# Long convolution on eight cores: the taps of a channel in one interleaved transfer, bulk loads on ScalarE's queue

## The diff under test

A line of taps now holds both halves, column by column: 40 high taps, then 40 low ones. So a row on a partition is 3,840 elements instead of twice 1,920, and one transfer brings it, without the first and last column, which are zero; GpSimd clears the three tap buffers once in the first stage. The spreading operations read with a stride of 80 elements instead of 40. The loads of x and `x1` move from SyncE's queue to ScalarE's, `x1` in chunks of 4 channels instead of 8. The small taps get four buffers instead of two and are issued at another step, the corners of `ring_x` one step earlier, and the experts' weights are loaded in five parts.

```diff
-STEP = TR + KL + 1
+TALL = TR + KL + 1
+STEP = 2 * TALL
 LARGE_AT = TC * STEP + TR
 RUN = 3 * TC * STEP
-LINE = RUN + (TC - 1) * STEP + TR
+LINE = 4 * TC * STEP
+FILLED = slice(STEP, RUN - STEP)
...
 PLACES = 2
-SMALL_RING = 2
+SMALL_RING = 4
+SMALL_FIRST = 2
 RING = 3
 PER_LOAD = 4
 HALF_ROWS = ROWS // 2
-X1_CHUNK = 8
+X1_CHUNK = 4
...
 def load_taps(eng, lines, channel_buffers, c):
 
     (x_c, taps, small_taps, x_loaded, t_loaded, small_loaded) = channel_buffers
-    for half in range(2):
-        eng.dma_start(taps[c % RING][:, half, :], bass.AP(lines.tensor, lines.offset + (half * C + c) * LINE,
-                                                          [[STEP, TC], [1, TR], [1, RUN]])).then_inc(t_loaded[c % RING], 16)
+    eng.dma_start(taps[c % RING][:, FILLED], bass.AP(lines.tensor, lines.offset + c * LINE + FILLED.start,
+                                                     [[STEP, TC], [1, TR], [1, FILLED.stop - FILLED.start]])).then_inc(t_loaded[c % RING], 16)
 
...
-            sp.wait_ge(lines_stored, 48)
+            sp.wait_ge(lines_stored, 32)
+            sp.wait_ge(taps_cleared, RING)
             load_taps(sp, lines, channel_buffers, 0)
             load_small_taps(sp, small_lines, channel_buffers, 0)
             for n in range(1, PLACES):
                 load_pair(sp, x_tile, channel_buffers, n)
             for c in range(1, RING):
                 load_taps(sp, lines, channel_buffers, c)
-            for n in range(1, SMALL_RING):
+            for n in range(1, SMALL_FIRST):
                 load_small_taps(sp, small_lines, channel_buffers, n)
 
...
-                if n == LINES_STORED:
-                    act.wait_ge(hi_made, 1)
-                    act.dma_start(lines[0], line_hi[:]).then_inc(lines_stored, 16)
                 if n == LINES_STORED + 2:
                     act.wait_ge(lo_made, 1)
-                    act.dma_start(lines[1], line_lo[:]).then_inc(lines_stored, 16)
+                    act.dma_start(lines, line[:]).then_inc(lines_stored, 16)
                 if n == SMALL_STORED:
...
             pool.memset(tile_x[:], 0.0).then_inc(tiles_set, 1)
+            for t in taps_of_ring:
+                pool.memset(t[:], 0.0).then_inc(taps_cleared, 1)
...
-                dve.tensor_scalar(taps_of(line_hi, LARGE_AT, STEP, KL), wl[:], W_SCALE, None, ALU.mult).then_inc(hi_made, 1)
+                dve.tensor_scalar(taps_of(line, LARGE_AT, STEP, KL), wl[:], W_SCALE, None, ALU.mult).then_inc(hi_made, 1)
 
             def lines_low(dve):
                 dve.wait_ge(hi_made, 1)
-                dve.scalar_tensor_tensor(taps_of(line_lo, LARGE_AT, STEP, KL), wl[:], W_SCALE, taps_of(line_hi, LARGE_AT, STEP, KL),
+                dve.scalar_tensor_tensor(taps_of(line, LARGE_AT + TALL, STEP, KL), wl[:], W_SCALE, taps_of(line, LARGE_AT, STEP, KL),
                                          ALU.mult, ALU.subtract).then_inc(lo_made, 1)
 
...
-        PREPARE, MOVE, SPREAD, CONVOLVE, MOMENTS, VARIANCE, FINISH = 0, 1, 3, 4, 5, 6, 7
-
-        EXPERTS_LOADED, EXPERTS_HALVED = 20, 32
+        PREPARE, MOVE, X1_LOADED, SPREAD, CONVOLVE, MOMENTS, VARIANCE, FINISH = 0, 1, 2, 3, 4, 5, 6, 7
+
+        EXPERTS_LOADED, EXPERTS_HALVED = (17, 19, 21, 23, 25), 36
...
         def every_shift(c, half):
 
-            whole = taps[c % RING][:, half, :]
+            whole = taps[c % RING][:, half * TALL:]
             return bass.AP(whole.tensor, whole.offset, [list(whole.ap[0]), [TR, 5], [STEP, 3 * TC], [1, TR]])
...
-            def load_next(n):
-
-                if n + PLACES < PAIRS:
-                    sp.wait_ge(centred, n + 1)
-                    load_pair(sp, x_tile, channel_buffers, n + PLACES)
-
             def load_rest(c):
 
-                if c % X1_CHUNK == 0:
-                    n = c // X1_CHUNK
-                    sp.dma_start(x1[:, n * X1_CHUNK:(n + 1) * X1_CHUNK, :], x_own[n]).then_inc(x1_loaded[n % 2], 16)
-                if c == EXPERTS_LOADED:
-                    experts.load(sp)
+                if c in EXPERTS_LOADED:
+                    experts.load(sp, EXPERTS_LOADED.index(c))
                 if c in BIASES_PLACED:
                     place_biases(sp, bias_dram, rel_bias, placed, BIASES_PLACED.index(c))
 
             def load_next_small_taps(n):
 
-                if n + SMALL_RING < PAIRS:
-                    sp.wait_ge(conv_done, 2 * n + 2)
-                    load_small_taps(sp, small_lines, channel_buffers, n + SMALL_RING)
+                if n >= SMALL_FIRST:
+                    before(sp, conv_done, 2 * (n - SMALL_RING) + 2)
+                    load_small_taps(sp, small_lines, channel_buffers, n)
 
             for n, t in ((0, scale), (1, shift)):
                 sp.dma_start(t[:], (bn_scale, bn_shift)[n].rearrange("(o c) f -> o (c f)", o=1).broadcast_to([PIX, 2 * C])
                              .rearrange("p (c f) -> p c f", f=2)).then_inc(params_loaded, 16)
-            staggered(C, [(end_of_pair(lambda n: corners_moved(sp, n)), MOVE + 1), (first_of_pair(load_next), MOVE), (first_of_pair(lambda n: edges_moved(sp, n)), MOVE), (load_rest, MOMENTS),
-                          (end_of_pair(load_next_small_taps), MOMENTS)])
+            staggered(C, [(first_of_pair(load_next_small_taps), PREPARE), (end_of_pair(lambda n: corners_moved(sp, n)), MOVE),
+                          (first_of_pair(lambda n: edges_moved(sp, n)), MOVE), (load_rest, MOMENTS)])
...
+            def load_next(n):
+
+                if n + PLACES < PAIRS:
+                    act.wait_ge(centred, n + 1)
+                    load_pair(act, x_tile, channel_buffers, n + PLACES)
+
+            def load_x1(c):
+
+                if c % X1_CHUNK == 0:
+                    n = c // X1_CHUNK
+                    act.dma_start(x1[:, n * X1_CHUNK:(n + 1) * X1_CHUNK, :], x_own[n]).then_inc(x1_loaded[n % 2], 16)
+
...
-                act.wait_ge(t_loaded[c % RING], 32 * (c // RING + 1))
+                act.wait_ge(t_loaded[c % RING], 16 * (c // RING + 1))
...
-            staggered(C, [(first_of_pair(halves), PREPARE), (spread_high, SPREAD), (end_of_pair(finish), FINISH), (copy_large, CONVOLVE),
-                          (copy_small, CONVOLVE), (load_next_taps, SPREAD), (end_of_pair(deviation), VARIANCE)])
+            staggered(C, [(first_of_pair(halves), PREPARE), (first_of_pair(load_next), PREPARE), (spread_high, SPREAD), (end_of_pair(finish), FINISH),
+                          (copy_large, CONVOLVE), (copy_small, CONVOLVE), (load_next_taps, SPREAD), (load_x1, X1_LOADED),
+                          (end_of_pair(deviation), VARIANCE)])
...
-    def load(sp):
-        for e in range(EXPERTS):
+    def load(sp, e):
+        if e < EXPERTS:
             sp.dma_start(first[0:C, e * HID:(e + 1) * HID], w1[e]).then_inc(loaded, 16)
             sp.dma_start(second[:, e], w2[e].rearrange("(m p) c -> p m c", p=128)).then_inc(loaded, 16)
             sp.dma_start(bias2[:, e:e + 1], b2[e].rearrange("(n o) -> n o", o=1)).then_inc(loaded, 16)
+            return
         sp.dma_start(first[C:BIASED, :], b1.rearrange("(o e) n -> o (e n)", o=1).broadcast_to([2, EXPERTS * HID])).then_inc(loaded, 16)
         sp.dma_start(gate[0:C, :], gate_w).then_inc(loaded, 16)
...
```

More of the change, by code:

```diff
@@ L151, with load_pair @@
 SMALL_LOADS = 5
-def load_pair(sp, x_tile, channel_buffers, n):
+def load_pair(eng, x_tile, channel_buffers, n):
     (x_c, taps, small_taps, x_loaded, t_loaded, small_loaded) = channel_buffers
     first = 2 * n % PER_LOAD
-    sp.dma_start(x_c[:, n % PLACES], x_tile[2 * n // PER_LOAD, :, first:first + 2, :]).then_inc(x_loaded[n % PLACES], 16)
+    eng.dma_start(x_c[:, n % PLACES], x_tile[2 * n // PER_LOAD, :, first:first + 2, :]).then_inc(x_loaded[n % PLACES], 16)
 def norm_statistics(nc, x_tile, w_large, w_small, lines, small_lines, pix_mean, pix_rstd, tiles_set, tile_x, ident,
@@ L177, in norm_statistics @@
         ws = sb("p1_ws", [C // 2, 2, KS, KS])
-        line_hi = sb("p1_line_hi", [C, LINE], F16)
-        line_lo = sb("p1_line_lo", [C, LINE], F16)
+        line = sb("p1_line", [C, LINE], F16)
         small_line = sb("p1_small_line", [C // 2, EDGE_ROWS, SMALL_COLS, TR, 2, 2], F16)
@@ L195, in norm_statistics @@
         ffn, attention = (prepare(nc, ctx) for prepare in (prepare_ffn, prepare_attention))
+        taps_cleared, taps_of_ring = sem("p1_taps_cleared"), channel_buffers[1]
         block = ctx.enter_context(nc.Block())
@@ L252, in _ @@
             act.activation(pix_mean[:], total[:, 0:COLS], ACT.Copy, scale=1.0 / C).then_inc(mean_made, 1)
-            act.wait_ge(cleared, 3)
+            act.wait_ge(cleared, 2)
             act.activation(root[:], eps[:], ACT.Sqrt).then_inc(root_loaded, 1)
@@ L287, in _ @@
             dve.memset(total_sq[:], 0.0).then_inc(sums_cleared, 1)
-            for t in (line_hi, line_lo):
-                dve.memset(t[:], 0.0).then_inc(cleared, 1)
+            dve.memset(line[:], 0.0).then_inc(cleared, 1)
             dve.memset(eps[:], LNC_EPS).then_inc(cleared, 1)
```

(12 more changed lines are left out.)

## What the kernel has to compute

```python
def _dw_conv_bn(x, w, gamma, beta):
    y = jax.lax.conv_general_dilated(x, w, window_strides=(1, 1), padding=((p, p), (p, p)),
                                     feature_group_count=C)      # one kernel per channel
    mean = jnp.mean(y, axis=(0, 2, 3), keepdims=True)
    var = jnp.var(y, axis=(0, 2, 3), keepdims=True)
    return (y - mean) * jax.lax.rsqrt(var + EPS) * g + b

out = _dw_conv_bn(x, w_large, gamma_large, beta_large)      # 31 x 31
out = out + _dw_conv_bn(x, w_small, gamma_small, beta_small)  # 5 x 5
```

## The kernel as it stood

| | |
|---|---|
| time, median of 3 | 1685.42 us (1681.77 to 1690.01) |
| the profiled execution: time, span | 1684.87 us, 1683.1 us |
| spans of the 8 cores | 1659.2 to 1683.1 us |
| TensorE (PE) busy | 1467.5 us, 87% |
| VectorE (DVE), ScalarE (ACT), GpSimd (POOL) busy | 1246.7 us, 1046.5 us, 463.3 us |
| mean granted clock of TensorE, this core | 0.944 of full speed |
| ScalarE's DMA queue (q10) | 28038 packets, 95.50 MB, 25.6% of the span of 16 DMA engines |
| SyncE's DMA queue (q1) | 49756 packets, 106.37 MB, 26.6% |
| large taps: transfers | 186 from ScalarE, 480 KB each, median 9.0 us to landing |

### Its profile

How to read it: one execution, slowest core, us unless ns; L and a number is a source line. 1 busy time by engine, 2 the same in 40 slices (tenths; PEclk the granted TensorE clock), 3 DMA queues, 4 the chain that set the end, 5 groups by cost and what they waited for, 6 DMA issues and landing times. The chain is left out here.

```text
span 1683.1 us, 33594 instructions; the slowest of 8 cores (1659.2 to 1683.1 us)
## 1 busy us (share of the span) xinstructions
PE 1467.5 (87%) x12114; PEld 983.1 (58%) x12114; DVE 1246.7 (74%) x2647; ACT 1046.5 (62%) x1643; POOL 463.3 (28%) x612
## 2 busy tenths in 40 slices
PE   5857989799899899899986879977989886799998
PEld 2325667576666577667664535535666664466665
DVE  6865667577676577667646988978999995488888
ACT  3534555455555465555544648956888885688886
POOL 5000221212222122212226831102555554111110
PEclk9988999899999999999997989987999997599999
DMA  9998999999999999999960000000000000011212
GB/s 249 249 218 193 206 225 224 211 214 224 208 222 202 215 229 232 213 226 229 210 134 1 1 1 1 1 1 2 3 3 3 3 2 2 16 55 55 55 55 59
DMA packets 77958, 204.01 MB, mean 121 GB/s; under 512 B 17204, under 2 KB 36344, under 8 KB 77618
## 3 DMA queue, kind: packets, MB, share of 16 engines
q1 hardware_dynamic: 49756, 106.37, 26.6%
q10 hardware_dynamic: 28038, 95.50, 25.6%
HBM read 169.38 MB, written 4.89 MB: 104 GB/s over the span
## 5 line engine op out<-in xcount | busy, mean ns | idle before, releaser
L538 PE MATMUL p_large<-tile_x,p_matrices 128*128 128x240 f16 (+5 forms) x1440 | 430.6, 299 | 13.5 <-DVE p_matrices L684 13.5
L539 PE MATMUL p_large<-tile_x,p_matrices 128*128 128x240 f16 (+5 forms) x1440 | 430.4, 299 | 0.0
L540 PE MATMUL p_large<-tile_x,p_matrices 128*128 128x240 f16 (+5 forms) x1440 | 429.4, 298 | 0.0
L511 POOL TENSOR_TENSOR x<-x,p_small_part 128x336 f32<-128x336 f32 x47 | 43.1, 917 | 582.8 <-ACT p_small_part L648 582.8
L599 ACT ACTIVATE p_matrices<-taps 128x1920 f16<-128x1920 f16 x96 | 172.4, 1796 | 28.5 <-issue 28.5
L538 PEld LDWEIGHTS p_large<-tile_x,p_matrices 128*128 128x128 f16 x1440 | 147.0, 102 | 69.0 <-ACT p_matrices L599 14.2
L692 DVE BATCH_NORM_STATS2 p_part<-p_y 128x6 f32<-128x448 f32 x96 | 60.2, 627 | 170.6 <-PE p_means L578 89.1
L539 PEld LDWEIGHTS p_large<-tile_x,p_matrices 128*128 128x128 f16 x1440 | 142.3, 99 | 55.0 <-issue 3.9
L540 PEld LDWEIGHTS p_large<-tile_x,p_matrices 128*128 128x128 f16 x1440 | 142.4, 99 | 51.7 <-issue 5.0
L1790 POOL TENSOR_TENSOR a_p_lo<-a_p_f,a_p_hi 128x384 f16<-128x384 f32 x128 | 114.3, 914 | 120.3 <-ACT a_p_f L1641 119.6
L621 ACT ACTIVATE p_y<-p_large 128x336 f32<-128x336 f32 x96 | 42.4, 442 | 148.1 <-PE p_large L540 148.1
(11 more groups left out here) (354 smaller groups left out, 4019.0 us busy)
## 6 DMA issues: line engine op xcount, KB each, us to landing
taps<-lines ACTq DMA_DIRECT2D x186, 480.0 KB, 9.0
x_c<-in_x_tile SPq DMA_DIRECT2D x48, 448.0 KB, 9.0
p_ring_x<-tile_x SPq DMA_DIRECT2D x192, 83.5 KB
m_gates<-gates SPq DMA_DIRECT2D x16, 588.0 KB, 4.9
p_x_in<-in_x_tile SPq DMA_DIRECT2D x20, 448.0 KB, 8.3
x<-in_x_own SPq DMA_DIRECT2D x12, 672.0 KB, 10.4
p_ring_x<-tile_x SPq DMA_DIRECT2D x96, 75.5 KB
p_x_in<-in_x_tile SPq DMA_DIRECT2D x20, 336.0 KB, 9.8
```

Of the source, the lines that this page charges most:

```text
L538: pe.matmul(out, t_hi, hi, start=first, stop=False)
L539: pe.matmul(out, t_hi, lo, start=False, stop=False)
L540: return pe.matmul(out, t_lo, hi, start=False, stop=last)
```

## Measured

The kernel now needs 2.8% more time.

The changed kernel takes 1730.5 us (1725.1 to 1736.1) beside 1683.8 us, the median of four runs of the kernel before: 1.0278 times the time of before, with an interval of 1.0247 to 1.0308. It is slower by 47 us, and the loss lies in the convolution: on every core of both kernels 804 to 808 us remain from the start of the last spreading of large taps by ScalarE or VectorE to the end.

A forecast was written before the change was run, and what follows sets the result against it. TensorE was taken to bound the convolution at 14.2 us a pair, nearly level with transfers at 13.7. Removing all waits would save 1.5 us on each of 46 pairs, 69 us; 1.0 us, 46 us, was taken: 1640 us, range 1617 to 1667.

The forecast's parts named there:

- TensorE needs 14.2 us a pair: In the convolution, 104 matmuls a channel pair take TensorE 14.2 us at full clock; the pair took 15.7 us.
- The taps should cost 4.0 us per MB instead of 4.5: Large taps in ScalarE's queue, in 7,360-byte rows, take the first stage's rate: 7.4 us a pair instead of 8.8.
- 13.7 us of transfers fit under 14.2 us: Per convolution pair, 7.4 us of taps and 6.3 us of the other queue's work fit under TensorE's matmuls.
- What is left in SyncE's queue is small and lands early: In the convolution, SyncE's remaining small transfers land early, easing TensorE's 41.7 us of waits ahead of the small convolution.
- The risk named: In the convolution, long rows gain nothing and late x holds up the halves: 0.4 us more a pair; slower had 0.05.
- The end it gave, 1704 us: Total kernel time if the risk named came true, with 0.4 us more a pair in the convolution.
- Clearing the tap buffers: GpSimd work in the first stage, claimed to lie in that stage's shadow; no size given.

## Review

### Why the prediction was wrong

The prediction was 1640 us (1617 to 1667), by better use of the DMA engines; the change takes 1730.5 us. The main cause is the large taps' rows of 7,360 bytes in ScalarE's DMA queue, beside which the small transfers in SyncE's queue land late. With the same taps in two transfers of half the columns, rows of 3,680 bytes, the kernel took 1680.8 us, 50 us less; with two transfers of which one kept rows of 7,040 bytes it took 1723.4 us.

- That TensorE needs 14.2 us a pair and loses the rest to waits ahead of the small convolution and to a lower clock was right. With each channel's taps in four transfers with rows of 1,840 bytes 609 matmuls passed in the 84 us from 588 us on, nearly the 614 of the kernel before at full clock.
- "The taps should cost 4.0 us per MB instead of 4.5" failed. The 4.0 came from the first stage, as if all of it were rows of 7 KB in one queue. There 11.0 of 20.8 MB came in rows of 7,168 bytes and 5.4 MB in rows of 1,344, with 82.0% of the DMA engines' time in SyncE's queue and 15.5% in ScalarE's. In the changed kernel ScalarE's queue took 0.668 x 580 / 86.8 = 4.5 us per MB, and with nothing but the long taps in it 4.4. Length was not what made a byte cheap: one row of 7,360 bytes took 533 ns in the median of the trace's packets, one of 3,680 bytes 242 ns, and one of 1,840 bytes 114 ns. Why rows of 7,168 bytes took only 458 ns in the first stage, whether by the other queue's traffic or by how the taps lie in DRAM, stays open.
- "13.7 us of transfers fit under 14.2 us" treated the DMA engines as a sum of busy time. The sum was not what mattered: their share fell from 0.97 to 0.92 and the kernel became slower. What ends last is a chain of two small steps in SyncE's queue: edge pixels land, then the corners are issued, then they land. All 15 waits of over 0.9 us ahead of the small convolution, from 250 to 830 us, end 59 or 60 ns after the last event of that chain.
- "What is left in SyncE's queue is small and lands early" is the step that turned the sign. The queue did get lighter, 29.3 MB instead of 53.7 in the same 580 us, and its transfers came later: the time from the issue of a pair's last edge to that of its first corner was over 12 us in 8 of 33 pairs instead of 2 of 36, and TensorE's wait ahead of the small convolution rose from 41.7 to 64.0 us. From the last edge's issue to the corners' landing it is 19.8 us in the median, where it was 13.5. That each short packet waits for a row of the other queue is inferred, not seen engine by engine, but the runs fit it: in the median of the eight cores the wait was 62.4, 58.9, 45.9, 35.2 and 7.5 us with rows of 7,360, 7,040, 3,840, 3,680 and 1,840 bytes, and 24.1 us with long rows when the small taps were left out of the queue. By the Trainium skill (DMA: Bandwidth & Descriptors, "Queues, rings and completion order") each DMA engine takes turns between the queues that have work, a packet at a time; these waits agree, if a long row counts as one packet.
- The move of x and `x1` was put down as help and is a cost of its own. With them back on SyncE the changed kernel took 1708.0 us, 22.5 us less; with short rows 1657.2 instead of 1680.8 us. The two costs, some 50 and 23 us, are more than the 47 us lost, for the rest of the change gains: the 1657.2 us, with interleaved taps, short rows and the bulk loads on SyncE, are 1.9% under the kernel before. Likely, though no run shows it, ScalarE's queue then has rows waiting at nearly every turn; its share was 66.8% with them and 50.4% without.
- The risk named, that long rows gain nothing and x comes late behind the taps, was right in its first half and wrong in its second: VectorE waited for x 0.9 us in all. The end it gave, 1704 us, fell short because it priced only transfers that take longer, not ones that land later.
- Clearing the tap buffers was nearly free: three times 3.3 us of GpSimd in the first stage. The first work of the convolution starts at 114.4 us instead of 112.2.

### What to carry to other kernels

Where one DMA queue carries bulk and another short transfers on which an engine waits, the rows of the bulk can set the latency of the short ones, so try cutting bulk rows until the bulk itself comes late: in this kernel 7,360 to 1,840 bytes was worth 79 us. A light queue is not a quick one, and a busy share near 1 does not say that rate is the limit; follow one wait back to the transfer that ended it, and look at when that was issued. Price a transfer from rows of the same transfers or of a stretch with the same company, and look at the DMA share when a transfer is cut: the cut by partitions brought it to 0.66.

### What the runs showed that was not expected

- Cutting the taps into two transfers of 64 partitions, with rows and bytes the same, cost 153 us and left the DMA engines at a share of 0.66; cutting them into two by columns gained 50 us.
- The same transfers in four pieces of 1,840 bytes, with twice as many issues on ScalarE as in two, moved 223 GB/s from 250 to 830 us, against 201 of the changed kernel: short rows cost no rate here. Byte for byte they were cheaper, 114 ns for 1,840 bytes (62 ns per 1,000 bytes) against 533 ns for 7,360 (72 ns).
- The interleaved layout, with its 4% fewer bytes, is a gain once the rows are short: with the bulk loads on ScalarE, 1680.8 us in rows of 3,680 bytes against 1698.1 us with two lines in rows of 3,840 bytes.
